# Finishing the attention output on ScalarE and GpSimd, and a wait of the expert stage moved to the load that needs it

**Profiler page.** How to read it: one execution, slowest core, us unless ns; L and a number is a source line. 1 busy time by engine, 2 the same in 40 slices (tenths; PEclk the granted TensorE clock), 3 DMA queues, 4 the chain that set the end, 5 groups by cost and what they waited for, 6 DMA issues and landing times. The chain is left out here.

```text
span 2506.6 us, 46628 instructions
## 1 busy us (share of the span) xinstructions
PE 2169.0 (87%) x13540; PEld 1869.0 (75%) x13540; DVE 1897.0 (76%) x3480; ACT 1507.6 (60%) x2667; POOL 332.2 (13%) x401
## 2 busy tenths in 40 slices
PE   7599899899996857999999999968788889983787
PEld 6488687787785647999999999866667767772665
DVE  5799899899995566776777776724378888884887
ACT  3399799797993316666766666623267667762121
POOL 1230120200001001000100000022121111112200
PEclk9799999999998868999999999988889999996898
DMA  7621222212115735666666766645564444436100
GB/s 250 221 77 34 69 71 56 66 40 63 42 34 172 248 140 195 243 206 249 238 217 225 251 227 213 216 129 184 214 145 115 119 114 118 116 74 193 51 9 17
DMA packets 228495, 354.71 MB, mean 142 GB/s; under 512 B 79110, under 2 KB 137242, under 8 KB 228300
## 3 DMA queue, kind: packets, MB, share of 16 engines
q1 hardware_dynamic: 211388, 311.10, 38.7%
q0 software_dynamic: 9232, 28.83, 3.6%
q10 hardware_dynamic: 7680, 12.59, 2.1%
HBM read 271.47 MB, written 76.62 MB: 139 GB/s over the span
## 5 line engine op out<-in xcount | busy, mean ns | idle before, releaser
L954 DVE TENSOR_TENSOR a_pt_lo<-a_t,a_pt_hi 128x512 fp32r<-128x512 f32 x768 | 501.8, 685 | 77.3 <-ACT a_pt_hi L866 62.0
L866 ACT ACTIVATE a_pt_hi<-a_t 128x512 fp32r<-128x512 f32 x768 | 431.7, 597 | 185.4 <-PE a_t L788 150.1
L788 PE MATMUL a_t<-a_ident,a_p 128*128 128x128 f32 x3072 | 432.0, 279 | 29.0 <-DVE a_pt_lo L954 27.8
L859 ACT ACTIVATE a_p<-a_s,a_nmax 128x1024 f32<-128x1024 f32 x384 | 427.9, 1114 | 44.9 <-DVE a_nmax L946 35.1
L788 PEld LDWEIGHTS a_t<-a_ident,a_p 128*128 128x128 f32 x3072 | 359.1, 142 | 116.0 <-DVE a_pt_lo L954 44.7
L1895 DVE TENSOR_TENSOR e_w_lo<-e_raw,e_w_hi 128x1024 fp32r<-128x1024 f32 x276 | 323.3, 1221 | 52.6 <-ACT e_w_hi L1790 52.1
L801 PE MATMUL a_o<-a_pt_hi,a_vz 128*128 128x512 f32 x768 | 339.5, 442 | 7.7 <-issue 6.1
L946 DVE CUSTOM_DVE_ANT_0 a_s<-a_s,a_bias 128x1024 f32<-128x1024 f32 x256 | 313.0, 1223 | 4.2 <-PE a_s L777 2.6
L777 PE MATMUL a_s<-a_ks,a_qs 128*128 128x512 f32 x768 | 270.7, 408 | 44.4 <-DMA a_ks<-k0s 19.7
L802 PE MATMUL a_o<-a_pt_lo,a_vz 128*128 128x512 f32 x768 | 304.8, 397 | 0.0
L1790 ACT ACTIVATE e_w_hi<-e_raw 128x1024 fp32r<-128x1024 f32 x276 | 276.8, 1085 | 45.0 <-DMA e_raw<-in_L_ffn_W_dram 32.0
(11 more groups left out here) (378 smaller groups left out, 4120.2 us busy)
## 6 DMA issues: line engine op xcount, KB each, us to landing
e_raw<-in_L_ffn_W_dram SPq DMA_DIRECT2D x276, 512.0 KB, 5.6
a_ks<-k1s SPq DMA_DIRECT2D x64, 256.0 KB
a_ks<-k0s SPq DMA_DIRECT2D x192, 64.0 KB
k1s<-r_k_hi SPq DMA_DIRECT2D x8, 1024.0 KB, 4.3
k1s<-r_k_lo SPq DMA_DIRECT2D x8, 1024.0 KB, 7.0
v1s<-g_v_st SPq DMA_DIRECT2D x8, 1024.0 KB, 5.3
a_qs<-q1s SPq DMA_DIRECT2D x64, 128.0 KB
a_kl<-k1s SPq DMA_DIRECT2D x32, 256.0 KB
```

The lines of the kernel that those rows point to most:

```text
L788: ins = pe.transpose(t_ps[t % 2][:, u * P:(u + 1) * P], p[j % NP][:, u, t * P:(t + 1) * P], ident[:])
L859: act.activation(p[j % NP][:, t, :], s_ps[t % 2][:], ACT.Exp, bias=nmax[:, jb, t:t + 1], scale=-1.0, accum_out=sums[:, jb, t:t + 1]).then_ ...
L866: act.activation(pt_hi[t % NB4][:], t_ps[t % 2][:], ACT.Copy).then_inc(hi_moved.sem, 1)
L954: dve.tensor_tensor(pt_lo[t % NB4][:], t_ps[t % 2][:], pt_hi[t % NB4][:].bitcast(F32), ALU.subtract).then_inc(lo_moved.sem, 1)
```

**Timings so far.**

| | us |
|---|---|
| median of 3 runs (2504.47 to 2513.53) | 2509.79 |
| profiled execution, its own time | 2508.31 |
| its span in the trace | 2506.6 |
| busy over the span: TensorE / VectorE / ScalarE / GpSimd | 2169.0 / 1897.0 / 1507.6 / 332.2 |
| second attention, first maximum to last factor sum | 1822.9 to 2264.7 |
| TensorE's weight loads waiting in it for VectorE's use of a factor | 35.0, in 28 waits |
| one read-back after a maximum on VectorE / after an exponential on ScalarE | 0.142 / 0.206 |
| 40 us from 2160 us on: TensorE / VectorE / ScalarE busy | 38.02 / 37.18 / 31.10 |
| experts: SyncE held until the second bias was in DRAM | 25.5, once, to 976.2 |
| experts: ScalarE waiting for the second tile's first weights | 13.8, to 981.0 |

**Reference program.**

```python
# first expert layer: eight experts, top 2, three matrices each
scores = jnp.einsum('bnd,ed->bne', x, expert_tokens)
_, topk_idx = jax.lax.top_k(scores, 2)
for i in range(8):
    w = jnp.mean((topk_idx == i).astype(x.dtype), axis=-1, keepdims=True)
    h = gelu(x @ W1[i] + b1[i]); h = gelu(h @ W2[i] + b2[i])
    outputs = outputs + (h @ W3[i] + b3[i]) * w

# second attention: batch 4, 512 queries, 1024 keys + 1 null key, 8 heads of 64
sim = jnp.einsum('bhid,bhjd->bhij', q * scale, k)      # k, v begin with the null key and value
attn = jax.nn.softmax(sim, axis=-1)
out = jnp.einsum('bhij,bhjd->bhid', attn, v)
return layer_norm(out.transpose(0, 2, 1, 3).reshape(b, n, 512) @ w_out, out_gamma)
```

**Modification.** In the second attention VectorE no longer touches the factor tiles. ScalarE copies each of the eight to SBUF (`copy_factor`), which frees the PSUM bank, and GpSimd multiplies the raw output by the first and adds the second (`join`), placed between its value splits. The factor tiles are made in slots 2, 4, 5, 6, 8, 9, 10 and 12 of the chunk's end instead of 2 to 7, 12 and 13. Stores are issued three slots after a head's last factor instead of one. In the expert stage SyncE's wait for the second bias goes from ahead of the second tile's loads to the load of that bias for a narrow tile. The first attention keeps its code path on VectorE.

```diff
+            f_sb = [[sp.sb(f"f_sb{i}_{part}", [P, S]) for part in range(2)] for i in range(2)]
...
-            ENDS = [(2, 0, 0), (3, 0, 1), (4, 1, 0), (5, 1, 1), (6, 2, 0), (7, 2, 1), (12, 3, 0), (13, 3, 1)]
+            ENDS = [(2, 0, 0), (4, 0, 1), (5, 1, 0), (6, 1, 1), (8, 2, 0), (9, 2, 1), (10, 3, 0), (12, 3, 1)]
...
+        o_made = Count(sp.sem("o_made"), GC)
+        STORE_AFTER = 3 if null else 1
...
@@ GpSimd @@
-                with pool.Fori(0, B) as b:
-                    for g in range(groups):
-                        split_v(b, g)
+                def join(k, g):
+
+                    n, i = k * GC + g, g % 2
+                    f_used.wait(pool, 2 * n + 2)
+                    o_copied.wait(pool, n + 1)
+                    stored[i].wait(pool, (n // 2) * 32)
+                    pool.tensor_tensor(o_out[i][:], o_raw[:, g, :], f_sb[i][0][:], ALU.mult).then_inc(o_scaled, 1)
+                    pool.wait_ge(o_scaled, n + 1)
+                    pool.tensor_tensor(o_out[i][:], o_out[i][:], f_sb[i][1][:], ALU.add).then_inc(o_made.sem, 1)
+
+                split_v(0, 0)
+                for h in range(B * heads):
+                    k, g = h // CH, h % CH
+                    if g == 0 and k:
+                        join(k - 1, GC - 2)
+                    if g == GC - 1:
+                        join(k, 0)
+                    if h + 1 < B * heads:
+                        split_v((h + 1) // heads, (h + 1) % heads)
+                    if g == 0 and k:
+                        join(k - 1, GC - 1)
+                    if g == GC - 1:
+                        join(k, 1)
+                for e in range(GC - 2, GC):
+                    join(B * heads // CH - 1, e)
...
@@ ScalarE @@
+            def copy_factor(b, chunk, n, g, part):
+                k = b * chunks + chunk
+                f_made.wait(act, k * NE + n + 1)
+                o_made.wait(act, k * GC + g - 1)
+                apart(act, spare)
+                act.activation(f_sb[g % 2][part][:], f_ps[:], ACT.Copy).then_inc(f_used.sem, 1)
...
+                if null and end_at(j, t):
+                    copy_factor(b, *end_at(j, t))
...
@@ VectorE @@
-                if end_at(j, t):
+                if end_at(j, t) and not null:
                     use(b, *end_at(j, t))
...
@@ experts, SyncE @@
                 if narrow(n):
+                    sync.wait_ge(b2_put, 32)
                     sync.dma_start(b2_row[:].bitcast(F32), b2s[bass.ds(e, 1)].rearrange("a s n -> (a s) n")
                                    ).then_inc(b2_loaded, 16)
...
             for q in range(CH):
                 load_chunk(0, e0, q)
-            sync.wait_ge(b2_put, 32)
             with sync.Fori(0, ROUNDS) as r:
```

More of the change, by code:

```diff
@@ L573, in stage_attention @@
         f_used = Count(sp.sem("f_used"), NE + 1)
+        o_scaled = sp.sem("o_scaled")
+        o_made = Count(sp.sem("o_made"), GC)
+        STORE_AFTER = 3 if null else 1
         stored = [Count(sp.sem(f"stored{i}"), 32) for i in range(2)]
@@ L704, in _ @@
             else:
-                with pool.Fori(0, B) as b:
-                    for g in range(groups):
-                        split_v(b, g)
+                o_made.start(pool)
+                def join(k, g):
[21 more added lines that the diff above has]
+                    join(B * heads // CH - 1, e)
         @block.sync
@@ L848, in _ @@
             o_copied.start(act)
+            if null:
+                f_used.start(act)
             for i in range(2):
@@ L870, in copy_o @@
                 weighed.wait(act, (k + 1) * KT * group)
-                f_used.wait(act, (b * chunks + g // GC - 1) * NE + LAST[g % GC] + 1)
+                if null:
+                    o_made.wait(act, (b * chunks + g // GC - 1) * GC + g % GC + 1)
+                else:
+                    f_used.wait(act, (b * chunks + g // GC - 1) * NE + LAST[g % GC] + 1)
                 act.activation(o_raw[:, g % GC, :], o_ps[:], ACT.Copy).then_inc(o_copied.sem, 1)
@@ L888, in store @@
                 i, at = g % 2, slice((chunk * GC + g) * WIDE, (chunk * GC + g + 1) * WIDE)
-                f_used.wait(act, k * NE + n + 1)
+                if null:
+                    o_made.wait(act, k * GC + g + 1)
+                else:
+                    f_used.wait(act, k * NE + n + 1)
                 for part in range(2):
@@ L903, in slot @@
                     copy_rows(b, j // CH)
[L904 to L908, removed]
+                before = end_at(j, t - STORE_AFTER) if t >= STORE_AFTER else end_at(j - 1, KT + t - STORE_AFTER)
+                if before and before[1] == LAST[before[2]]:
+                    store(b, *before[:3])
+                if null and end_at(j, t):
+                    copy_factor(b, *end_at(j, t))
             for tile in range(5):
@@ L913, in _ @@
             copy_o(B - 1, groups - 1)
-            for before in [end_at(heads - 1, KT - 1)] + [end_at(heads, t) for t in range(KT)]:
+            last = [end_at(heads - 1, t) for t in range(KT - STORE_AFTER, KT)] + [end_at(heads, t) for t in range(KT)]
+            for before in last[STORE_AFTER:] if null else ():
+                if before:
+                    copy_factor(B - 1, *before)
+            for before in last:
                 if before and before[1] == LAST[before[2]]:
@@ L932, in _ @@
             cols.start(dve)
-            f_used.start(dve)
+            if not null:
+                f_used.start(dve)
             def biased_max(b, tile):
@@ L1005, in use @@
                 f_made.wait(dve, k * NE + n + 1)
[L1006 to L1013, removed]
+                o_copied.wait(dve, k * GC + g + 1)
+                stored[i].wait(dve, (k * (GC // 2) + g // 2) * 32)
+                dve.tensor_tensor(o_out[i][:], o_raw[:, g, :], f_ps[:], ALU.mult).then_inc(f_used.sem, 1)
             def slot(b, j, t):
@@ L1031, in _ @@
             for t in range(KT):
-                if end_at(heads, t):
+                if end_at(heads, t) and not null:
                     use(B - 1, *end_at(heads, t))
```

**Predicted.** VectorE was taken to bound the second attention's chunk ends before, ScalarE after. From 2509.8 us, 11 us for the experts and 15 us net for the second attention were subtracted: 2484 us, range 2466 to 2500.

**Outcome.** The kernel now needs 1.1% less time.

The changed kernel takes 2479.74 us (median of 4 runs, 2471.1 to 2486.6) against 2507.13 us for the kernel before in 4 runs of its own; the ratio is 0.9887, 95% interval 0.9865 to 0.9908, about 28 us less. The profiled execution took 2486.6 us, with a span of 2484.6 us, 22 us less than the span before.

A forecast was written before the change was run, and what follows sets the result against it.

The forecast's parts named there:

- 11 us from the experts: Expert stage start: earlier weight loads remove TensorE's 8.9 us idle and about 2.5 us of the half-clock stretch.
- 15 us net from the second attention: Second attention: 2.5 us gained per chunk, 20 us over eight chunks, less about 5 us at the very end.
- The attention's reason: Second attention chunk ends: taking eight products and sums of 0.69 us from VectorE cuts 29.5 us to 27 us.
- 27.9 us of VectorE's work in a chunk end: Last 16 slots of a chunk: 22.4 us of slot work plus 5.5 us for eight products and sums on VectorE.
- wait 1 us for each of the eight factors: Chunk ends of the second attention: TensorE waits 1 us for each of VectorE's eight products and sums in turn.
- The rival, that the gain is in the work's place: Second attention: the prediction's own claim, eight passes moved off VectorE gain 2.5 us a chunk; no separate chance given.
- The prediction's strongest case for a slower kernel: Second attention: ScalarE's 64 copies, 38 us, lengthen the slots while VectorE's saving was slack; 2542 us, slower 0.05.
- ScalarE as the new limit: Chunk ends of the second attention: with eight copies of 0.6 us ScalarE needs 26.8 us and limits these slots.
- The tail: End of the second attention: four factors instead of two and the last GpSimd pair follow the last weighing, about 5 us.

**Why the prediction was right in its time and wrong in its reason.**

- **The time.** Predicted 2484 us in 2466 to 2500; measured 2479.74, 28 us less than before (ratio 0.9887, 0.9865 to 0.9908). Two terms were forecast, 11 us from the experts and 15 us net from the second attention. With the experts' wait moved alone the kernel took 2498.03 us (ratio 0.996, 10 us); with the attention change alone 2493.91 us (ratio 0.994, 15 us).
- **The experts: right.** SyncE stood 25.5 us for the second bias before it loaded the second tile's weights, which don't need it. TensorE then had 8.9 us idle and 5 us at half clock. With that wait at the load that reads the bias both are gone, and the stage is 12.5 us shorter in the changed kernel (720.9 to 708.4 us), 10.4 us with this part alone; the estimate of 11 us came from those two rows.
- **The attention's reason: wrong.** A slot is one key tile of one head; a chunk end is the 16 slots in which the factors of four heads are made. The prediction counted 27.9 us of VectorE's work in a chunk end as what limits it, and had the gain come from taking the eight factor passes off it. That step failed. With the factors spread over the slots as in the change, the stores issued two slots behind a head's last factor instead of one, and all of the work left on VectorE, the kernel took 2494.2 us, ratio 0.994: the same gain. Its chunk ends take 27.6 us against 29.4 before and 27.5 with the attention change alone. The 27.9 us, added up from durations, were above what VectorE needs, for its passes of 0.69 us start 0.60 us apart: in the trace of before it is busy for 25.75 us of a chunk end of 29.35.
- **The main cause of the attention's gain,** as far as the runs part it, is the handover of the one factor bank. Where an even slot and the odd one behind it both made a factor, TensorE had to wait until VectorE had got past its 1.29 us maximum and used the first, and the weighing (the product with the values) and turning behind the second factor waited too: the odd slot took 1.91 us instead of 0.61, four times in each chunk end. Spread over the slots this happens twice. TensorE's waits for the bank in the whole stage fell from 39.1 us to 24.2 us with the spreading and the later stores, and to 16.1 us in the changed kernel. The prediction had TensorE wait 1 us for each of the eight factors; the trace has four waits of 1.25 us in a chunk end, in the first seven all for the use of a head's first factor.
- **The rival, that the gain is in the work's place,** is left with little in the changed kernel: next to the spreading alone with stores two slots behind, the move to ScalarE and GpSimd with stores three slots behind shortened the slots of the stage by another 4.1 us (424.7 to 420.6) and lengthened the tail, from the last weighing to the next stage's first load, by 5.1 (9.9 to 15.0). This isn't the price of the move alone, as its stores fall in slots 7, 9, 12 and 15, three of them odd, where the other kernel's fall in 6, 8, 11 and 14.
- **The two ways are alternatives.** Moved work in packed slots, with four pairs of factor buffers and stores three slots behind, took 2486.78 us (ratio 0.9929), and TensorE waited 10.4 us for the bank. So the move can shorten the handover as well. It needs its surroundings: packed slots with two pairs of buffers and stores two slots behind took 2535.3 us (ratio 1.0102), and there TensorE also stood 16.5 us for value splits that GpSimd did late, behind its factor passes.
- **What the prediction didn't see: the stores.** It never spoke of the slot in which ScalarE issues them. The spread slots with the stores left one slot behind took 2527.83 us, 20 us slower than before; one slot more of delay made 34 us of difference. An even slot hides the 1.1 us of issuing two stores beside the exponential; an odd slot pays 0.9 us for it (1.53 instead of 0.61 with the factors in their old slots and the stores one slot later, ratio 1.0032), and more when ScalarE must also stand for the output. The prediction's strongest case for a slower kernel, 2542 us, was that ScalarE's copies lengthen the slots; what did make kernels slower was the store slots. The attention change alone still pays in slots 7 and 15 (1.88 and 1.57 us instead of 0.61).
- **ScalarE as the new limit: mostly wrong.** With its 64 copies cut from 38.8 to 18.0 us, by copying a quarter of each factor tile, the slots got 5.6 us shorter, a quarter of what was taken off. In a chunk end of 27.45 us ScalarE stands for 5.0 us and TensorE for 1.8. The chunk end was forecast at 27 us and took 27.5: that the number came out is in part luck, as ScalarE was not the limit that it was worked out from.
- **The tail: right in kind, too small.** 5 us were forecast for factors and GpSimd passes behind the last weighing; it grew from 7.6 to 14.9 us, 7.3 us. GpSimd's last pair alone waited 2.37 us for a store of its buffer. With 18.6 us gained in the slots, where 20 were forecast, the second attention gained 11.3 us in the trace and not 15.
- Two stores hold ScalarE's queue for 1.13 us, and the next high part (ScalarE's copy of the turned weights) starts 0.18 us behind them. The Trainium skill, Perfetto Trace Analysis, DMA Instruction — HWDGE (DVE, Sync), says that the issuing sequencer becomes free for its next instruction only when the descriptors are generated and its semaphore work is done. The traces agree.
- **Left open:** what a load of exactly 44 us on VectorE would cost in the changed kernel. A pass of VectorE added in each factor slot brought the kernel back to 2508.59 us (ratio 1.0002) and its slots from 420.6 to 435.5 us, as the prediction's reason would have it. But the passes took 57.9 us in all and held up GpSimd's: in slots 4 and 12, where most of them took 1.43 to 1.68 us beside a pass of GpSimd, the chunk end lost 1.9 us, and 1.7 us as a whole. So a part of VectorE's load in the gain is not ruled out. Nor was it tried what the packed slots owe to the four buffers and what to their mostly even store slots, nor the whole change with its stores in even slots.

**What to carry to other kernels.**

Before work is moved off a busy engine, look at who waits for its result in turn: a single buffer handed back and forth in neighbouring slots can cost more than the load, and one idle slot between two uses can give the same gain with no work moved. A DMA issued from a computing engine's queue belongs beside a long instruction of that engine; the same stores one slot later or earlier changed this kernel by 34 us. When two parts of a change each fail alone and gain together, read what a third part (here, the delay of the stores) does for both.

**What the runs showed of the hardware.**

- Back-to-back passes of 0.68 to 0.69 us on VectorE start 0.60 us apart (1988.84, 1989.44), and ScalarE's of 0.60 us about 0.5 us apart (1996.39, 1996.87). Adding the durations of such short passes overstates what a full VectorE needs, by about a seventh.
- VectorE's added pass reads SBUF twice and took 0.675 to 1.676 us, 965 ns on average, while its passes of the same size with one operand in PSUM kept 0.69 us beside GpSimd's work. GpSimd's passes lengthened to 1.42 us on average. The Trainium skill, SBUF — State Buffer, SBUF: two separate sides, says that a VectorE instruction with two SBUF inputs and a GpSimd instruction that reads SBUF exclude one another for their whole length. The trace agrees: the passes above 1.4 us all lie beside a pass of GpSimd, and the longest is 1.0 us above the shortest, near the 1.28 us of a GpSimd pass.
- A wait of TensorE can cost twice. In the kernel with the spread slots alone it stood 3.34 us for the bank until 2003.67; in the 3 us from 2004 on the granted clock was 0.50, or 1.2 GHz, and its products took 0.63 us and started 0.43 us apart, instead of 0.39 and 0.23.
